# A two-layer Perceiver block on one core: TensorE fillers, two weight packs, part-by-part sums, experts picked on logits, new orders

## The edit

The first weights come in two packs; the second (value and output weights of the first attention) is sent after three pieces of the context.

```diff
 EARLY = [("ident", 128), ("bq0", 1), ("bk0", 1), ("bv0", 1), ("wq0", 128), ("wk0", 128), ("wk1", 128), ("bk1", 1),
-         ("headsum", 64), ("own8", 8), ("wv0", 512), ("wo0", 128), ("bo0", 128)]
+         ("headsum", 64), ("own8", 8)]
+NEXT = [("wv0", 512), ("wo0", 128), ("bo0", 128)]
...
             context(2)
+            sp.dma_start(following[:, :], next_d).then_inc(sig("next_in"), 16)
             sp.dma_start(ctok[0], ctok_d[:, 0:CTX // 2]).then_inc(sig("ctok_in0"), 16)
```

```diff
+            def keep_busy(name, count):
+                pe.wait_ge(sig(name), count)
+                while True:
+                    mm(bank[2][:, 0:P], wt("ident"), early[:, 0:P], start=True, stop=True)
+                    yield
...
-                c=linear_stages(0), d=experts())
+                c=linear_stages(0), d=experts(), F=keep_busy("o0_ready", 2), G=keep_busy("s1_min", 2 * UNITS))
```

```diff
-                pe.wait_ge(sig("ffh_ready" if h else "gelu_ready"), 8 if h else 1)
-                for t in range(HT):
-                    for n in range(4):
-                        last = mm(A[:, P * t:P * (t + 1)], hT[:, HTOK * n + P * t:HTOK * n + P * (t + 1)],
-                                  wt("w2")[:, P * n:P * (n + 1)], start=(n == 0), stop=(n == 3))
+                if not h:
+                    pe.wait_ge(sig("gelu_ready"), 1)
+                for n in range(4):
+                    if h and n != 1:
+                        pe.wait_ge(sig("ffh_ready"), (6, 6, 7, 8)[n])
+                    for t in range(HT):
+                        last = mm((B if h else A)[:, P * t:P * (t + 1)], hT[:, HTOK * n + P * t:HTOK * n + P * (t + 1)],
+                                  wt("w2")[:, P * n:P * (n + 1)], start=(n == 0 and t == 0), stop=(n == 3), skip_group_check=True)
+                    if h and n % 2 and n < 3:
+                        yield
```

```diff
-                ch.link(v.tensor_tensor(ge(mr[3]), ge(mr[2]), wide(one(2)), ALU.mult))
-                ch.link(v.tensor_reduce(one(3), ge(mr[3]), AX_X, ALU.max))
-                yield
-                ch.link(v.tensor_tensor(ge(mr[4]), ge(mr[3]), wide(one(3)), ALU.not_equal))
+                ch.add(v.tensor_tensor(ge(mr[4]), ge(mr[0]), wide(one(0)), ALU.not_equal))
...
+                if h:
+                    pe.wait_ge(sig("onehot_ready"), 1)
+                    mm(dst, wt("ones"), mr[5][:, 0:RE], start=True, stop=False, skip_group_check=True)
+                    mm(dst[:, E1:], wt("ones"), mr[5][:, 0:E1], start=False, stop=False, skip_group_check=True)
+                    yield
```

```diff
-                ch.link(v.reciprocal(t0, t0))
-                yield
+                ch.add(v.reciprocal(t0, t0))
+                yield
+                ch.join()
...
-        "P2 b2 P3 a P a4 b a2 b2 S b T2 b T S T S V T2 S b T2 b T2 S b T2 V b2 T2 S V T b T2 b T2 S V T4 V T2 "
+        "P a2 b F6 P2 b P2 a b a2 F a3 F14 a F2 a F2 b F S T b T S b T2 b T2 V b T2 S2 V T2 S T2 b T V b T2 b "
```

More of the change, by code:

```diff
@@ L135, in wt @@
                 return early[0:rows, ce[name][0]:ce[name][1]]
+            if name in cn:
+                return following[0:rows, cn[name][0]:cn[name][1]]
             return late[0:rows, cl[name][0]:cl[name][1]]
@@ L621, in _, with spreads, statistics @@
             norms, xver = [0, 0], [0, 0]
-            def spreads(ch, src3, tiles):
+            def spreads(ch, src3, tiles, h=None):
+                if h is not None:
+                    dve.wait_ge(sig(f"x{h}_new"), xver[h])
                 for t in tiles:
                     ch.add(v.bn_stats(st3[:, t, :], src3[:, t, :]))
+            def statistics(ch, h, tiles, eps, extra=None):
                 ch.join()
-            def statistics(ch, h, tiles, eps, extra=None):
                 for t in tiles:
                     ch.add(v.bn_aggr(ag3[:, t, :], st3[:, t, :]))
+                yield
                 ch.join()
@@ L639, in statistics @@
                     second = slice(TT + tiles.start, TT + tiles.stop)
-                    ch.link(v.tensor_scalar(veps[:, ts], ag3[:, ts, 1], eps, None, ALU.add))
-                    ch.link(v.reciprocal(veps[:, second], veps[:, ts]))
-                    ch.link(v.tensor_tensor(veps[:, second], veps[:, second], ag3[:, ts, 1], ALU.mult))
+                    ch.add(v.tensor_scalar(veps[:, ts], ag3[:, ts, 1], eps, None, ALU.add))
+                    yield
+                    ch.join()
+                    ch.add(v.reciprocal(veps[:, second], veps[:, ts]))
+                    yield
+                    ch.join()
+                    ch.add(v.tensor_tensor(veps[:, second], veps[:, second], ag3[:, ts, 1], ALU.mult))
+                    yield
+                    ch.join()
                     v.tensor_scalar(veps[:, second], veps[:, second], extra, None, ALU.add).then_inc(sig(f"ln_var{h}"), 1)
@@ L655, in normalize_twice @@
                 first, second = (rstd[:, k + tiles.start:k + tiles.stop] for k in (0, TT))
-                ch.link(v.tensor_tensor(second, second, first, ALU.mult))
+                ch.add(v.tensor_tensor(second, second, first, ALU.mult))
+                yield
+                ch.join()
                 for t in tiles:
@@ L677, in local @@
                 spreads(ch, x3, range(TT))
-                statistics(ch, 0, range(TT), EPS_OUTER)
+                yield from statistics(ch, 0, range(TT), EPS_OUTER)
                 yield
@@ L708, in local @@
                     dve.wait_ge(sig("e0_exp"), h + 1)
-                    ch.link(v.tensor_reduce(sm0, e, AX_X, ALU.add))
+                    ch.add(v.tensor_reduce(sm0, e, AX_X, ALU.add))
                     yield
-                    ch.link(v.reciprocal(rs0, sm0))
+                    ch.join()
+                    ch.add(v.reciprocal(rs0, sm0))
+                    yield
+                    ch.join()
                     v.tensor_tensor(e, e, wide(rs0), ALU.mult).then_inc(sig("p0_ready"), 1)
@@ L740, in small_stages @@
                     dve.wait_ge(sig("wexp_raw"), 1)
-                    ch.link(v.tensor_scalar(wexp, wexp, -1.0, None, ALU.mult))
-                ch.link(v.memset(now(dec33), 0.0))
-                ch.link(v.tensor_scalar(now(dec33), now(dec33), wexp, None, ALU.add))
+                    ch.add(v.tensor_scalar(wexp, wexp, -1.0, None, ALU.mult))
+                    yield
+                    ch.join()
+                ch.add(v.memset(now(dec33), 0.0))
                 yield
+                ch.join()
+                ch.add(v.tensor_scalar(now(dec33), now(dec33), wexp, None, ALU.add))
+                yield
+                ch.join()
                 dve.wait_ge(sig(f"xo{h}_ps"), 1)
@@ L748, in small_stages @@
                 yield
-                spreads(ch, x3, tiles)
+                spreads(ch, x3, tiles, h)
                 yield
-                statistics(ch, h, tiles, EPS_OUTER)
+                yield from statistics(ch, h, tiles, EPS_OUTER)
                 yield
@@ L830, in small_stages @@
                 v.tensor_scalar(wl, ex, 1.0, None, ALU.add).then_inc(sig("w_ready"), 1)
+                yield
                 dve.wait_ge(sig("w_ready"), h + 1)
+                ch.add(v.tensor_scalar(t0, wl, -1.0, 1e-30, ALU.add, ALU.max))
                 yield
-                ch.link(v.tensor_scalar(t0, wl, -1.0, 1e-30, ALU.add, ALU.max))
-                ch.link(v.reciprocal(t0, t0))
+                ch.join()
+                ch.add(v.reciprocal(t0, t0))
                 yield
+                ch.join()
                 ch.add(v.scalar_tensor_tensor(t1, wl, 1.0, ex, ALU.is_equal, ALU.mult))
-                ch.link(v.tensor_tensor(t0, t0, ex, ALU.mult))
+                ch.add(v.tensor_tensor(t0, t0, ex, ALU.mult))
                 yield
+                ch.join()
                 dve.wait_ge(sig("ln_ready"), h + 1)
-                ch.link(v.tensor_tensor(t0, t0, lw, ALU.mult))
-                ch.link(v.tensor_tensor(t0, t0, t1, ALU.add))
+                ch.add(v.tensor_tensor(t0, t0, lw, ALU.mult))
+                yield
+                ch.join()
+                ch.add(v.tensor_tensor(t0, t0, t1, ALU.add))
+                yield
+                ch.join()
                 v.scalar_tensor_tensor(sp, logit, 0.0, t0, ALU.max, ALU.add).then_inc(sig("softplus_ready"), 1)
@@ L850, in small_stages @@
                 ch.add(v.tensor_tensor(f4[0], a_j, a_e, ALU.is_gt))
-                ch.link(v.tensor_tensor(f4[1], a_j, a_e, ALU.is_equal))
+                ch.add(v.tensor_tensor(f4[1], a_j, a_e, ALU.is_equal))
                 yield
+                ch.join()
                 before = wt("before").unsqueeze(1).broadcast_to([P, HT, E0 * E0])
                 f3 = fc1.rearrange("p (t k) -> p t k", t=HT)
-                ch.link(v.tensor_tensor(f3, f3, before, ALU.mult))
-                ch.link(v.tensor_tensor(fc0, fc0, fc1, ALU.add))
+                ch.add(v.tensor_tensor(f3, f3, before, ALU.mult))
                 yield
-                ch.link(v.tensor_reduce(t1, fc0.rearrange("p (k j) -> p k j", j=E0), AX_X, ALU.add))
```

(124 more changed lines are left out.)

89 lines of the change are left out of this document (52 added, 37 removed), and 24 rows, old and new, of the table TURNS.

## What the kernel has to compute

```python
x = x + L0_xattn(layernorm(x), ctx)     # each query sees 16 keys of its own, 16 heads
x = x + L0_attn(layernorm(x))           # RWKV recurrence over the 32 steps
x = x + L0_ffn(layernorm(x))            # shared + top 2 of 8 experts, hidden 64
x = x + L1_xattn(layernorm(x), ctx, ctx, mask)   # full attention, 16 heads of 8, 512 keys
x = x + L1_attn(layernorm(x))           # inner norm, linear attention, inner norm, FFN 512 with gelu
x = x + L1_ffn(layernorm(x))            # top 1 of 16 experts, 32 slots each, hidden 512

# the last step's routing
score = softmax(xf @ Wg + bg)
gate, idx = max(score), argmax(score)
pos = sum((cumsum(onehot(idx)) - 1) * onehot(idx))
keep = pos < cap                                  # cap = 32
h = relu(buf @ W1 + b1); y = h @ W2 + b2          # per expert, buf: tokens by slot
out = where(keep, y[idx, pos] * gate, 0)
```

## The kernel as it stood

| | before |
|---|---|
| median of 3 runs | 275.88 us (273.75 to 277.01) |
| the profiled execution, its own time | 274.81 us |
| its span | 272.8 us |
| PE / DVE / ACT / POOL busy | 235.1 / 175.8 / 145.5 / 28.0 us |
| mean granted TensorE clock | 0.906 |

### Profiler output for the unedited kernel

One profiled execution on the slowest core, in us unless ns is written; L12 is line 12 of the kernel. 1 busy time (PEld: TensorE's weight loads), 2 busy tenths in 40 slices (PEclk: granted clock), 3 DMA queues, 4 the chain that ended last, 5 costly groups with the idle time before them and its releaser, 6 DMA issues.

```text
span 272.8 us, 5082 instructions
## 1 busy us (share of the span) xinstructions
PE 235.1 (86%) x1892; PEld 163.3 (60%) x1892; DVE 175.8 (64%) x491; ACT 145.5 (53%) x318; POOL 28.0 (10%) x47
## 2 busy tenths in 40 slices
PE   7899999989995985977999999999996684873996
PEld 5433976549574763455677656676764553653485
DVE  2565808799866976546737679969487496235272
ACT  2224541256359300399998999999785341411030
POOL 4000001010214103204004000100020112010000
PEclk9999999999999867587999999999999796586599
DMA  7999559000000005100005000000079960000001
GB/s 266 446 418 436 241 115 192 4 0 2 0 1 2 0 1 127 26 2 0 0 23 137 4 0 2 0 2 4 4 293 406 452 274 0 2 1 0 0 2 38
DMA packets 3399, 26.78 MB, mean 98 GB/s; under 512 B 432, under 2 KB 1456, under 8 KB 1840
## 3 DMA queue, kind: packets, MB, share of 16 engines
q1 hardware_dynamic: 3376, 26.47, 26.7%
HBM read 26.20 MB, written 0.26 MB: 97 GB/s over the span
## 4 chain that ended last, share of the span: by engine, by line
PE 56%; ACT 19%; DVE 12%; issue 9%; DMA 1%; POOL 1%; POOLq 0%; DVEq 0%; ACTq 0%
ACT ctx_sb L556 7%; PE bank L1299 6%; PE bank L1184 6%; PE bank L1162 5%; PE bank L1127 5%; ACT work_sb L567 4%; PE bank L1123 4%; PE bank L1285 3%; PE bank L1315 3%; PE bank L1260 2%; PE bank L1441 2%; PE bank L1151 1%; PE bank L1360 1%; PE bank L1472 1%; PE bank L1425 1%
## 5 line engine op out<-in xcount | busy, mean ns | idle before, releaser
L894 DVE CUSTOM_DVE_ANT_0 ctx_sb<-bank,mask_sb 128x512 f32<-128x512 f32 x64 | 41.1, 686 | 16.2 <-PE bank L1285 14.4
L556 ACT ACTIVATE ctx_sb<-ctx_sb,small_sb 128x512 f32<-128x512 f32 x64 | 46.7, 739 | 4.7 <-DVE small_sb L894 4.7
L1299 PE MATMUL bank<-early_sb,ctx_sb 128*128 128x128 f32 x256 | 38.3, 286 | 2.1 <-ACT work_sb L567 1.7
L1299 PEld LDWEIGHTS bank<-early_sb,ctx_sb 128*128 128x128 f32 x256 | 29.1, 146 | 16.2 <-issue 8.8
L567 ACT COPY work_sb<-bank 128x512 f32<-128x512 f32 x64 | 35.5, 594 | 1.7 <-PE bank L1299 1.4
L377 POOL TENSOR_TENSOR rstd_sb<-veps_sb,minus_half_sb 128x2 f32<-128x2 f32 (+1 forms) x13 | 10.1, 774 | 162.0 <-DVE veps_sb L637 129.3
L1285 PE MATMUL bank<-k_sb,work_sb 32*128 32x512 f32 x128 | 19.2, 671 | 2.7 <-DVE small_sb L894 2.5
L1127 PEld LDWEIGHTS bank<-late_sb,ctx_sb 128*128 128x128 f32 x128 | 17.2, 209 | 4.2 <-issue 4.1
L1315 PE MATMUL bank<-work_sb,v_sb 128*32 128x128 f32 x512 | 18.1, 285 | 1.3 <-ACT work_sb L567 1.3
L693 DVE SCALAR_TENSOR_TENSOR work_sb<-bank,early_sb,work_sb 128x512 f32<-128x512 f32 x16 | 11.9, 750 | 11.4 <-PE bank L1162 10.8
L1127 PE MATMUL bank<-late_sb,ctx_sb 128*128 128x128 f32 x128 | 18.2, 296 | 0.3 <-DVE v_sb L732 0.2
(11 more groups left out here) (247 smaller groups left out, 410.1 us busy)
## 6 DMA issues: line engine op xcount, KB each, us to landing
k_sb<-moe_w SPq DMA_DIRECT2D x1, 4096.0 KB, 13.5
ctx_sb<-moe_w SPq DMA_DIRECT2D x1, 4096.0 KB, 17.3
ctx_sb<-ctx SPq DMA_DIRECT2D x3, 1024.0 KB, 15.1
late_sb<-late SPq DMA_DIRECT2D x1, 2895.0 KB, 21.6
mask_sb<-ctx_tok SPq DMA_DIRECT2D x1, 2048.0 KB, 13.1
v_sb<-ctx_tok SPq DMA_DIRECT2D x1, 2048.0 KB, 27.4
mask_sb<-mask SPq DMA_DIRECT2D x4, 512.0 KB, 8.0
mask_sb<-mask SPq DMA_DIRECT2D x8, 256.0 KB, 4.5
```

The costliest lines, as they stand in the source:

```text
L556: s.activation(sc[u % NSC], sc[u % NSC], ACT.Exp, bias=smin[:, u:u + 1], scale=-1.0, accum_out=rsum[:, u:u + 1]).then_inc(sig("p1_ready"), 1)
L894: v.tensor_tensor_reduce(sc[u % NSC], bank[SB[u % GROUPS]][:, :], mask[:, KEYS * b:KEYS * (b + 1)], MASK_BIG, 3e38, ALU.add, ALU.min, smin ...
L1299: last = nc.tensor.transpose(bank[TB[u % 2]][:, P * k:P * (k + 1)], sc[u % NSC][:, P * k:P * (k + 1)], wt("ident"))
```

## A guess before measuring

TensorE bounds up to about 80 us, ScalarE from 114 to 205 us, serial chains 80 to 114 us and after 205. 275.9 - 9 (tail) - 3 - 1.5 (front) = 262.4 us; predicted 262 us, 8 in 10 between 254 and 271 us.

## On the chip

Change in run time: -5.5%.

The kernel takes 262.5 us (median of 4 runs, 259.56 to 263.77) against 276.44 us before (4 runs, 273.75 to 278.43). The ratio is 0.9453, 95% interval 0.9297 to 0.9609; this ratio and those further down count the fast runs alone (here with means of 260.5 and 275.5 us), leaving out a run over 1.5% above the fastest of its kernel, while the medians take in every run. The forecast was 262 us.

The account below looks back on a forecast made before the run.

Parts of the forecast that it names:

- two stretches: 80 to 114 us and after 205 us: short serial steps leave TensorE gaps, clock 0.67 and 0.50; most savings lie on the path.
- the tail: After 205 us: sum by parts, warmer dispatch and first products, and picking the expert on logits together save 9 us.
- the dispatch: In the tail: 3.78 us cold, 2.30 us in a warmer stretch; fillers save 1.6 us.
- the sum by parts: Second feed-forward sum, 3.78 us at half clock: summed part by part, about a quarter stays behind the last gelu, -2.8 us.
- first feed-forward product and experts' first product: In the tail: both products are cold too and should give about as much again, -2.5 us.
- pick and count: In the tail: picking on logits takes the exponential and four VectorE steps off the path, part counted ahead, -2 us.
- The front: Up to the scores: fillers and the first half's stage put first give -3 us, the smaller first pack -1.5 us.
- and that carries through a stage that ScalarE bounds: Scores starting about 3 us earlier keep that gain through the second attention's stage, 114 to 205 us.
- The smaller first pack: At the start: lets projections run before the first transposes at 7.68 us, about -1.5 us.
- The way to a slower end: Clock does not rise, 61 cold fillers of some 0.36 us delay real work (+11 us), parts save only 5: 282 us.

## Review

### Why the prediction was right, and where two of its terms were not

- **The main cause is TensorE's clock.** The forecast was that the change acts on two stretches in which a serial chain leaves TensorE idle and its clock low, and that fillers (products that nobody reads) raise it there. This was shown both ways: the kernel before with fillers alone went from 276.2 to 268.25 us, and the change without fillers took 271.36 us in place of 262.5 us. So 8 to 9 of the 13.9 us are the fillers' (7 to 11 us by the means of the runs that the ratio counts), by a mean granted clock of 0.974 in place of 0.906. With only the 35 filler turns of the tail taken out the change took 269.04 us, so these carry about 6.5 us. From 230 to 238 us the clock was 0.50 in the change without fillers and 0.99 with them, and the dispatch (the product that sorts the tokens to the experts) took 3.60 and 1.98 us. The Trainium skill's page "TensorE: Matmul & The Clock Gate" (What's actually happening) says that "the default state is throttled, and activity releases the throttle"; the trace agrees.
- **The rest of the change gives 5 to 6 us by the medians (4 to 8 us by the means)**, with or without fillers (276.2 to 271.36 us, 268.25 to 262.5 us). In the profile it lies in the tail: with all fillers taken out, the stretch from the last copy of probabilities to the end still went from 68.0 to 62.4 us, but the last copy itself began at 206.49 us in place of 204.78 us. Read where the clock was full, the sum by parts gave 0.8 us of it and the pick on the logits 1.35 us; 1.65 us are the first half's earlier feed-forward; what is left of it no run splits.
- **The tail was forecast at -9 us and gave -11.5 us.** Term by term: the dispatch -1.6 us forecast, -1.8 us measured; first feed-forward product and experts' first product -2.5 us forecast, -1.8 and -1.3 us measured (the experts' product took 3.64 us in place of 4.85 us, with and without fillers); pick and count -2 us forecast, -1.75 us measured. In the change the count ran at 0.62 of the clock; where it was 1.00, that step took 4.36 us with the pick on the softmax put back and 3.01 us with the pick on the logits. What the sum left out is the stretch ahead of it, from the last copy to the second half's feed-forward input, -2.35 us. There the first half's feed-forward sum begins 6.64 us after the last copy in place of 8.29 us, without fillers as well; as the timelines read, that is because TensorE now takes the feed-forward product ahead of the last outputs of the attention. From that sum on the stretch took 17.9 us in place of 18.7 us, and 20.5 us without fillers.
- **The sum by parts was put at -2.8 us, and it is right only beside a cold clock.** The step from the last gelu to the sum's end did lose 2.5 us, but with each part of the changed kernel's sum waiting for all four gelus again it grew back by only 0.8 us. The forecast took a quarter off the cold duration and added the clock elsewhere; both shorten the same 3.78 us product. The first feed-forward product has a floor of another kind: its gelu began at 228.71 us, 0.02 us after the end of an activation table load of 1.28 us, so here the table came last and not the product. The Trainium skill's page "ScalarE: Activation LUTs" (What ACT_TABLE_LOAD costs) has about 1283 ns for the load, and the trace agrees; it adds about 1380 ns of drain, which the trace does not show (ScalarE's last work ahead of the load ended at 227.40 us, the load began at 227.41 us).
- **The front was forecast at -4.5 us and gave -2.0 us in this pair of profiles; the step that failed is "and that carries through a stage that ScalarE bounds".** The first score minimum came 3.6 us earlier, but the score stage that follows took 92.5 us in place of 90.9 us. Even the 2.0 us are not sure: in four kernels alike up to the stage's end it ended (with the start of the last copy) at 202.8 to 204.8 us, against 204.8 us before. The stage took 91.3 to 94.8 us in six kernels with the new orders and 90.9 and 91.2 us in two with the old. In the new order more of the second half's small stages lie inside it, and ScalarE, which bounds the stage, has their work to do as well: 86.71 us busy in place of 85.37 us. These are the windows of the stage before and after the change:

```profile
113.93:204.78 90.85, 85.19 (x958) 59.45 (x958) 64.43 (x198) 85.37 (x208) 8.75 (x8) 0.96 0.12 36
110.34:202.80 92.46, 84.93 (x967) 60.54 (x968) 65.87 (x210) 86.71 (x211) 10.15 (x11) 0.96 0.17 51
```

  So 1.3 of the 1.6 us answer to moved work; in the two kernels with fewer fillers ScalarE was busy 87.00 us of their 94.7 and 94.8 us, and in the kernel before with fillers alone 85.44 us of 91.2 us. That the order moved that work is read from these windows; no run changed the order alone. The spread among the new orders goes with the clock at the start of the stage: from 110 to 120 us it was 0.50 to 0.61 in the kernels that took 94.7 and 94.8 us, and 1.00 in the one that took 91.3 us. That the clock is its cause is not shown.
- **The smaller first pack, which was to let projections run before the first transposes, was put at -1.5 us, and no run shows it.** With two packs the first projection started at 8.29 us, held by the first piece of the context, and no earlier than the first transposes before (7.68 us); with one pack it started at 7.33 us. That kernel took 263.08 us, 0.6 us more than the change by medians and 2.2 us more by the means, with intervals that overlap.
- **The way to a slower end did not come about**, but its mechanism, cold fillers ahead of real work in TensorE's order at some 0.36 us each, is there in small. Ahead of the second half's count the change ran five filler turns in 1.90 us (0.38 us each) at 0.62 of the clock, and the step from the gate's logits to the dispatch mask took 3.87 us. In the change with its first weights in one pack again the clock was 1.00 there: the same five took 1.36 us and the step 3.0 us, less than the 3.44 us of the change without fillers.

That the total was met to within 0.5 us is luck in part: in these profiles a tail that was 2.5 us better than forecast made up for a front that was 2.5 us worse.

### What to carry to other kernels

Where a serial chain of short steps leaves TensorE idle, price each of its products at the clock that the windows show: half of a 3.78 us product was clock, and products nobody reads, put into the gaps, won it back (8 to 9 us of 276 by medians). They can also run cold ahead of real work: at one place a step took 3.87 us so, and 3.0 us where the clock was full. Do not add the gain of a warmer clock and that of splitting the same product: alone each gave 2 us, together 2.5 us. An earlier start of a stage that another engine bounds is worth only what that stage does not lose by the work moved into it (here 3.6 us became 2.0 us in one pair of profiles, and less in others).

### What the runs showed that was not expected

- The clock did not do the same each time. In the change TensorE was busy 2.99 of the 4 us from 233 to 237 us, its longest gap was 0.98 us, and the clock was then 0.70 and 0.53 although TensorE was full from 237 us on:

```profile
233.00:235.00 2.00, 1.27 (x10) 1.05 (x8) 1.08 (x7) 0.00 (x0) 0.71 (x1) 1.00 0.02 4
235.00:237.00 2.00, 1.72 (x12) 1.41 (x13) 0.49 (x3) 1.11 (x2) 0.00 (x0) 1.00 0.00 0
237.00:239.20 2.20, 2.20 (x16) 2.20 (x16) 1.21 (x7) 0.79 (x2) 0.00 (x0) 0.70 0.00 0
239.20:241.40 2.20, 2.20 (x12) 2.18 (x12) 1.33 (x7) 0.00 (x0) 0.00 (x0) 0.53 0.00 0
241.40:243.30 1.90, 1.90 (x10) 1.37 (x8) 1.34 (x5) 0.00 (x0) 0.00 (x0) 1.00 0.00 0
```

  In the change with its first weights in one pack again TensorE did the same in the same steps, and the clock stayed at 1.00:

```profile
235.25:237.25 2.00, 1.27 (x10) 1.05 (x8) 1.08 (x7) 0.00 (x0) 0.71 (x1) 1.00 0.01 4
237.25:239.25 2.00, 1.73 (x13) 1.42 (x13) 0.48 (x3) 1.11 (x2) 0.00 (x0) 1.00 0.00 0
239.25:241.45 2.20, 2.20 (x21) 2.20 (x21) 1.34 (x8) 0.78 (x2) 0.00 (x0) 1.00 0.00 0
```

  Of four kernels that are alike in this stretch, the clock fell here in two (the change, and the one whose sum waits for all parts) and not in the other two; with the pick on the softmax it fell 5 us later and hit the dispatch. What decides it no run shows, and a step of 3 to 4 us read from one profile holds this difference of 0.9 us.
- The kernel before spread from 273.33 to 278.58 us on one chip, for the most part in step with its mean granted clock: 0.912 at 273.33 us, 0.906 at 274.83 us, 0.888 or 0.889 from 276.75 to 278.58 us.
- The first piece of the context landed earlier behind a larger first pack (7.33 us against 8.24 us), in one profile each; the cause is open.
